# A Mamba-2 block with a feed-forward tail on 8 cores: decay rows spread from 128 zero-padded rows right behind the turned channels, scan products moved between gate projection and output products

**Trace summary.** How to read it: one execution, slowest core, us unless ns; L and a number is a source line. 1 busy time by engine, 2 the same in 40 slices (tenths; PEclk the granted TensorE clock), 3 DMA queues, 4 the chain that set the end, 5 groups by cost and what they waited for, 6 DMA issues and landing times.

```text
span 269.4 us, 5065 instructions; the slowest of 8 cores (266.8 to 269.4 us)
## 1 busy us (share of the span) xinstructions
PE 259.4 (96%) x1880; PEld 204.3 (76%) x1880; DVE 208.4 (77%) x534; ACT 131.9 (49%) x273; POOL 82.7 (31%) x129
## 2 busy tenths in 40 slices
PE   8798989999999999999999999999999999999995
PEld 6798989897787787878787878787878777545444
DVE  4234998999699779869895979698969898632594
ACT  2046456773764547253726363654457356521320
POOL 2025230242514232448334132425242702200250
PEclk9999999999999999999999999999999999999999
DMA  6999999999999999999999999999999998403301
GB/s 100 308 303 331 307 341 344 350 341 331 276 318 284 352 279 345 255 381 288 350 279 359 325 312 374 296 353 276 374 243 384 365 300 162 158 0 99 156 2 39
DMA packets 31047, 74.36 MB, mean 276 GB/s; under 512 B 19747, under 2 KB 20175, under 8 KB 24239
## 3 DMA queue, kind: packets, MB, share of 16 engines
q1 hardware_dynamic: 30727, 73.82, 90.7%
q0 software_dynamic: 144, 0.20, 0.2%
q10 hardware_dynamic: 152, 0.02, 0.0%
HBM read 69.33 MB, written 0.37 MB: 259 GB/s over the span
## 4 chain that ended last, share of the span: by engine, by line
PE 79%; DMA 9%; SPq 4%; DVE 3%; POOL 1%; issue 1%; ACT 1%; DVEq 0%; POOLq 0%; ACTq 0%
PE psG L1013 22%; PE psH L1013 20%; PE psO L1091 18%; DMA wq<-in_w 9%; PE psY L1063 6%; PE psS L1042 3%; PE psT L1054 3%; PE psH L1091 3%; SPq L295 1%; POOL gs L505 1%; PE psY L1178 1%; SPq L328 1%; SPq L325 1%; PE psS L1178 1%; PE psH L1236 1%
## 5 line engine op out<-in xcount | busy, mean ns | idle before, releaser
L1013 PE MATMUL psH<-hT,wq 128*128 128x128 f32 x576 | 67.5, 276 | 2.4 <-DMA wq<-in_w 2.4
L1013 PE MATMUL psG<-hT,wq 128*128 128x128 f32 x576 | 69.0, 278 | 0.0
L1013 PEld LDWEIGHTS psG<-hT,wq 128*128 128x128 f32 x576 | 65.7, 192 | 3.4 <-issue 3.2
L1013 PEld LDWEIGHTS psH<-hT,wq 128*128 128x128 f32 x576 | 65.7, 192 | 2.8 <-DMA wq<-in_w 1.4
L730 DVE SCALAR_TENSOR_TENSOR cv<-psH,cw,cv 128x127 f32<-128x127 f32 (+2 forms) x216 | 56.8, 337 | 2.2 <-ACT cv L518 2.2
L518 ACT ACTIVATE cv<-psH,cb,cw 128x128 f32<-128x128 f32 x72 | 27.1, 456 | 55.3 <-PE psH L1013 55.3
L1091 PE MATMUL psO<-wo,xn 128*128 128x512 f32 x112 | 51.1, 598 | 0.0
L745 DVE TENSOR_TENSOR_SCAN LM<-psS,keep_gt 128x512 f32<-128x512 f32 x32 | 37.2, 1202 | 0.0
L1091 PEld LDWEIGHTS psO<-wo,xn 128*128 128x128 f32 x112 | 20.1, 190 | 19.8 <-issue 14.0
L548 ACT ACTIVATE xn<-xg,ncol 128x128 f32<-128x128 f32 x64 | 20.3, 389 | 26.4 <-DVE xg L769 26.4
L398 POOL TENSOR_TENSOR sq<-sq 128x256 f32<-128x256 f32 x15 | 11.9, 792 | 66.9 <-ACT sq L554 66.9
(11 more groups left out here) (223 smaller groups left out, 253.7 us busy)
## 6 DMA issues: line engine op xcount, KB each, us to landing
wq<-in_w SPq DMA_DIRECT2D x36, 1024.0 KB, 14.4
wo<-out_w SPq DMA_DIRECT2D x16, 1024.0 KB, 13.6
raw<-w_gate_up SPq DMA_DIRECT2D x11, 512.0 KB, 15.8
raw<-w_down SPq DMA_DIRECT2D x4, 704.0 KB, 15.1
gu_s<-ws_dram SPq DMA_DIRECT2D x1, 1408.0 KB, 6.9
cwt<-cond_wt SPq DMA_DIRECT2D x4, 256.0 KB, 8.5
c2wt<-cond_wt SPq DMA_DIRECT2D x1, 1024.0 KB, 5.6
guT<-q_raw SPq DMA_TRANSPOSE x22, 14.1
```

Of the source, the lines that this page charges most:

```text
L1013: last = M(ps[:, t * P:(t + 1) * P], wq[i % W_SLOTS][:, k, t * P:(t + 1) * P], hT[:, k, :], start=k == 0, stop=k == KT - 1)
```

**Starting point.**

| what | before |
|---|---|
| time, median of 3 runs (lowest, highest) | 271.57 us (271.15, 272.73) |
| time of the profiled execution: span of its slowest core | 269.4 us (cores 266.8 to 269.4) |
| TensorE (PE) busy | 259.4 us, 96% |
| VectorE (DVE) busy | 208.4 us, 77% |
| ScalarE (ACT) busy | 131.9 us, 49% |
| granted TensorE clock | 1.000 of full speed on core 2 |
| chain that ended last: TensorE | 79% |
| longest wait of PE for a DMA | wq, 2.4 us in total |
| output products of a step, by the chain | 3.44 us, in a step with a sum of squares 3.54 us and 0.12 us for the sum |
| turned channels of a step, by the chain | 0.44 us |

**Reference program.**

```python
# h: hidden states after a linear layer with routed low-rank experts, 128 tokens x 512
proj = h @ in_proj_w.T                                   # gate 8192, conv channels 10240, dt 128
gate, hBC, dt = jnp.split(proj, [INTER, INTER + CONV_DIM], axis=-1)
hBC = jax.nn.silu(causal_conv4(hBC) + conv_b)            # 4 taps along the tokens
hs, Bx, Cx = jnp.split(hBC, [INTER, INTER + G * N], axis=-1)
A_dt = -jnp.exp(A_log) * softplus(dt + dt_bias)          # a decay for each token and head, 128 heads
Lmat = jnp.exp(segsum(A_dt))                             # 128 x 128 for each head
M = (Cx @ Bx.T)[head % 8] * Lmat
y = M @ (hs * dt) + D * hs                               # 64 channels a head
xg = y * jax.nn.silu(gate)
normed = xg * rsqrt(mean(xg * xg, groups of 1024) + eps) * norm_weight
x = x + normed @ out_proj_w.T
x = x + quantized_ffn(rmsnorm(linear_with_lora(x)))      # the tail, 512 -> 1376 -> 512
```

**Change tried.** The buffers `rows` and `pick` grow from 48 to 128 partitions; the added rows of `rows` are zeroed by VectorE at the start, and the load of the decay rows waits for that. TensorE does `spread(q + 1)` directly behind `turn_hs(q)`, and `scan_product(q)` behind the gate projection instead of ahead of it. VectorE does the scans of q + 1 ahead of the taps in even steps, and skip and gate behind the scales of the raw weights; ScalarE does gate and decay ahead of scaling and squares; GpSimd does the root of a group ahead of the squares.

```diff
-        pick = sb("pick", [PARTS * PICK, PICK], BF16)
+        pick = sb("pick", [P, PICK], BF16)
-        rows = sb("rows", [PARTS * PICK, QH, SEQ], BF16)
+        rows = sb("rows", [P, QH, SEQ], BF16)
...
             pool.wait_ge(seg_stored, 16)
+            pool.wait_ge(rows_zero, 1)
...
-                if q == EARLY:
+                if 2 <= q <= EARLY and q % 2 == 0:
                     group_root(q // 2 - 1)
                 if q < NQ - 1:
                     squares(q)
-                if 2 <= q < EARLY and q % 2 == 0:
-                    group_root(q // 2 - 1)
...
+                if q + 1 < NQ:
+                    gate_act(q + 1)
+                if q == NQ - 3:
+
+                    conv_act(NBC + NQ - 1)
+                if q + 1 < NQ and q % 2:
+                    decay(q + 1)
                 normed(q)
                 if q < NQ - 1:
                     squares(q)
-                if q + 1 < NQ:
-                    gate_act(q + 1)
...
+            V.memset(rows[:], 0.0).then_inc(rows_zero, 1)
...
-                if q == NQ - 2:
-                    scan(NQ - 1)
                 if q and q % 2 == 0:
-
                     decay_times_g(q)
+                if q < NQ - 1 and q % 2 == 0:
+                    scan(q + 1)
                 if 0 < q < NQ - 2:
                     taps(NBC + q + 1)
...
-                if q < NQ - 2:
+                if q < NQ - 1 and q % 2:
                     scan(q + 1)
-                if q == NQ - 2:
-                    decay_times_g(NQ - 1)
-                    mean_of_group(q // 2 - 1)
-                skip_and_gate(q)
...
                 if 2 <= q < NQ - 2 and q % 2 == 0:
                     mean_of_group(q // 2 - 1)
+                if q == NQ - 2:
+                    decay_times_g(NQ - 1)
+                    mean_of_group(q // 2 - 1)
+                skip_and_gate(q)
...
-                    M(psS[half][:], pick[:, q:q + 1].to_broadcast([PARTS * PICK, P]),
+                    M(psS[half][:], pick[:, q:q + 1].to_broadcast([P, P]),
                       rows[:, half * QH // 2:(half + 1) * QH // 2, :], start=True, stop=True).then_inc(seg_ready, 1)
...
             for q in range(NQ):
                 if q < NQ - 1:
                     turn_hs(q)
+                if q + 1 < NQ:
+                    spread(q + 1)
                 if q + 2 < NQ:
                     project_conv(NBC + q + 2, hs_index(q + 2))
                 if q + 1 < NQ:
-
-                    spread(q + 1)
-                if q == NQ - 2:
-
                     project_gate(q + 1)
                 if q == 0:
                     pe.wait_ge(dts_done, 1)
+                if 2 <= q < NQ - 2 and q % 2 == 0:
+
+                    pe.wait_ge(x_done, q + 1)
+                    sum_squares(q // 2 - 1)
                 if q < NQ - 1:
                     scan_product(q)
                 if q == NQ - 2:
                     sum_squares(q // 2 - 1)
+                    turn_hs(NQ - 1)
+                if q:
+                    out_product(q - 1, range(QT))
                 if q == NQ - 2:
-
-                    turn_hs(NQ - 1)
-                if q < NQ - 2:
-                    project_gate(q + 1)
-                if 2 <= q < NQ - 2 and q % 2 == 0:
-                    sum_squares(q // 2 - 1)
-                if q:
-                    if q == NQ - 2:
-                        out_product(q - 1, range(0, 2))
-                        scan_product(NQ - 1)
-                        out_product(q - 1, range(2, QT))
-                    else:
-                        out_product(q - 1, range(QT))
+                    scan_product(NQ - 1)
```

More of the change, by code:

```diff
@@ L234, in build @@
         seg_stored, rows_loaded, acc_loaded = sem("seg_stored"), sem("rows_loaded"), sem("acc_loaded")
+        rows_zero = sem("rows_zero")
         adapter_loaded, ws_stored, ws_loaded = sem("adapter_loaded"), sem("ws_stored"), sem("ws_loaded")
@@ L607, in _ @@
                     conv_act(NBC + q + 1)
-                normed(q)
-                if q < NQ - 1:
-                    squares(q)
                 if q + 1 < NQ:
@@ L617, in _ @@
                     decay(q + 1)
+                normed(q)
+                if q < NQ - 1:
+                    squares(q)
             act.wait_ge(conv_done, NBC + NQ)
@@ L655, in _ @@
             V.memset(wide_rt[:], 0.0).then_inc(rt_zero, 1)
+            V.memset(rows[:], 0.0).then_inc(rows_zero, 1)
             V.memset(ones[:], 1.0).then_inc(dve_consts, 1)
             dve.wait_ge(consts, 7)
-            V.tensor_tensor(pick[:], ident[0:PARTS * PICK, 0:PICK], ident[0:PARTS * PICK, PICK:2 * PICK], ALU.add
-                            ).then_inc(dve_consts, 1)
+            V.tensor_tensor(pick[:], ident[:, 0:PICK], ident[:, PICK:2 * PICK], ALU.add).then_inc(dve_consts, 1)
             for b in range(QH // 2):
@@ L663, in _ @@
             dve.wait_ge(dve_consts, 2)
-            V.tensor_tensor(pick[:], pick[:], ident[0:PARTS * PICK, 2 * PICK:3 * PICK], ALU.add).then_inc(dve_consts, 1)
+            V.tensor_tensor(pick[:], pick[:], ident[:, 2 * PICK:3 * PICK], ALU.add).then_inc(dve_consts, 1)
             logit = psS[0][:, 0:NE]
```

**Predicted.** The prediction took TensorE to bound the kernel from about 50 to 230 us. Savings of some 0.9 us in eight ordinary steps, 1.2 in six with sums and 0.2 at the loop's end, about 2.3 us, gave 269.3 us, range 267.6 to 272.4.

**Effect.** Run time went down by 1.1%.

The changed kernel takes 268.59 us (median of 5 runs, 268.04 to 269.10), the kernel before 271.57 us in the same session: 0.9893 of it, 95% interval 0.9858 to 0.9928. The prediction was 269.3 us.

A forecast was written before the change was run, and what follows sets the result against it.

The forecast's parts named there:

- TensorE sets the pace of the loop: From about 50 to 230 us TensorE's products run back to back without waits, so only a channel-loop step's TensorE cost counts.
- A switch between the whole array and a part of it costs 0.2 us: In TensorE's channel loop, changing how much of the array is used costs about 0.2 us, as 3.77 against 3.57 us.
- The spread with 128 rows takes 0.44 us, as zero rows cost nothing: Full-height spread between transposes and convolution projection: about 0.44 us expected instead of 0.54, with 3.57 us for the projection behind it.
- Clearing the longer buffer lies in idle time: At the kernel's start, the longer clear was expected to fall in idle time.
- The rival, that the 0.2 us behind the spread comes from its bf16 and not its height, 273.4 us: Channel loop: padding saves nothing, each step 0.1 to 0.2 us longer, kernel 273.4 us; slower by over 0.5% given 0.14.
- 0.1 to 0.12 us less in a plain step, 0.2 in one that also sums squares: Net saving per channel-loop step; eight ordinary and six sum-of-squares steps give some 0.9 + 1.2 us.
- 0.2 us more at the end of the loop: At the end of the channel loop, a further saving of 0.2 us beyond that of the steps.
- The total, 2.3 us less: Whole kernel: some 0.9 + 1.2 us from the steps and 0.2 from the loop's end, about 2.3 us saved.
- VectorE's slack absorbs the later gated outputs: In the channel loop VectorE gets scans earlier and gated outputs later; its slack, with 2.76 us idle for a transpose, should absorb that.

**Why the prediction was right, and where it was not.**

The cause of the gain is the padding of the decay rows to the full height of the array, so that the products that spread them over the partitions no longer break the run of whole-array products. With 48 rows or 64 instead of 128 and all else as changed, the kernel took 1.007 times the time of before (272.6 and 272.8 us beside 270.7); with 128 rows 0.989 (268.59 beside 271.57). The 12 steps of the channel loop from the third to the fourteenth take 154.6 us before, 156.3 with all changed but 48 rows, and 152.7 with 128, a difference of 3.6 us between the last two. In the old order, the padding alone gives 154.6 - 153.4 = 1.2 us there, and for the whole kernel 0.994, interval 0.989 to 0.999.

- **TensorE sets the pace of the loop: right for these 12 steps.** Its products stand back to back there before and after, and a step shrank by what its pieces lost. In the last two steps the chain that ended last now goes over VectorE and ScalarE, from 208.9 to 227.5 us.
- **A switch between the whole array and a part of it costs 0.2 us: right.** Projections take 3.57 us behind full products and 3.77 behind scan products (64 columns) or a spread of 48 or 64 rows, and output products 3.63 behind scan products against 3.44. The switch into a low spread costs another 0.1 us (0.54 against 0.43). For the spread this is shown by changing nothing but its height; for the scan products it is read from their neighbours alone, as no run changed their width. The pause goes with weight loads that no longer overlap: behind the convolution projection the gate projection's first load starts 0.11 us ahead of its first product, behind the scan products together with it. The Trainium skill, "TensorEngine Tiling (Array Packing)", Key Properties, says that changing the tiling mode drains TensorE. The traces agree, if a product of fewer rows or columns counts as such a change: about 0.1 us on the way in and 0.2 us on the way back, with 64 rows no better than 48.
- **The spread with 128 rows takes 0.44 us, as zero rows cost nothing: right.** It takes 0.43 us, and its record is 379 ns with 128 rows and 381 with 48. The Trainium skill, "TensorE: Matmul & The Clock Gate", Why this matters for your kernels, has a single product of 32 rows take the same time as one of 128; the traces here agree for 48 and 128. The working had one slip that cost nothing: it got the 0.21 us for 512 columns from a set of 2048 columns in four passes in 1.72 us, but that is the time of half a set, 1024 columns; with 2048 it would have come to half of 0.21.
- **Clearing the longer buffer lies in idle time: right.** The clear takes 0.48 us at 1.8 us, and the decay rows are loaded at 32 us, as before.
- **The rival, that the 0.2 us behind the spread comes from its bf16 and not its height, 273.4 us: this did not happen.** A bf16 spread of 128 rows has no pause behind it: the projection takes 3.57 us. With the padding taken out, the loss that this rival described was there: 12.97 us a step, and 1.9 us on the whole kernel.
- **0.1 to 0.12 us less in a plain step, 0.2 in one that also sums squares: right**, 12.78 to 12.66 and 12.99 to 12.79, 1.9 us over the 12 steps. The order adds to the padding only what the steps with a sum show: 12.90 with the padding alone, 12.79 with both, because the 0.1 us that output products lose behind a sum goes under in the pause behind the scan products. In plain steps it adds 0.01. Gate projection saves 0.2 and the output products pay it back.
- **0.2 us more at the end of the loop: wrong.** The last two turns of channels are 6.66 us apart against 6.58: the 0.3 us that spread and gate projection save there ended in a new wait of 0.3 us for GpSimd's sum of squares, and from the last turn to the last two output records there are 11.49 us, as before. With the padding alone, in the old order, the two turns are 6.28 us apart, so the saving is there and the new order gives it up again.
- **The total, 2.3 us less: in part luck.** The measured 3.0 us has an interval of 2.0 to 3.9 us. In the profiled executions, as means over the 8 cores, the span is 2.9 us shorter, and 1.9 of it are the 12 steps. The first two steps give nothing: without a late weight the first takes 9.13 us against 9.33, but over both the cores need 22.4 us before and after, with what they wait for weights. The other 1.0 us lies ahead of the loop, whose first turn starts at 44.4 us and not at 45.4. Of that, 0.3 us is the first spread with the gate projection behind it, which the sum had left out. The remaining 0.7 us is no more than what this start varies by: in the profiled executions of the six other kernels it lies at 44.8 to 46.5 us. So 1.9 + 0.3 = 2.2 us have a cause that is shown; that this is near the forecast 2.3 comes of one term left out in place of the one at the loop's end.
- **VectorE's slack absorbs the later gated outputs: right for the kernel as changed, but the reason given was too easy.** The slack suffices only in the new order of the other engines. With the padding and TensorE's order but the old loops elsewhere, the kernel took 1.023 times the time of before (277.3 us), and with only VectorE's skip and gate put back ahead of the taps of the last channels, the scales of the raw weights and the mean of a group it took 277 to 278 us beside 272.7, in two executions. The share of each of the other edits was not taken apart further.

**What to carry to other kernels.**

On a TensorE that runs back to back, look at the chain for equal groups of products that take longer behind one neighbour than behind another: here 0.2 us where whole-array products follow products that use part of the rows or columns. Pad the contraction with zeros to 128 rows where it costs only memory, and put the products that must stay narrow next to each other or next to another pause. When products move on the engine that sets the pace, move with them what frees their banks on the other engines: scan products that start 3.5 us later in each step, with the other engines in their old order, made the kernel 6.6 us slower (277.3 beside 270.7), where the change as a whole gains 3.0.

**What the runs showed that was not expected.**

- The two halves of the change have opposite signs apart: over the 12 steps, the order alone costs 1.7 us, the padding alone saves 1.2, and both together save 1.9. Padding is worth 1.2 us in the old order and 3.6 in the new one.
- A pause of 2.5 us is paid twice. With skip and gate put back ahead on VectorE, TensorE waited 2.5 us for a sum of squares near the loop's end. On core 5 it was busy for only 1.24 of 4 us, and the granted clock averaged 0.60 over the next 4 us, which is the lower of its two levels (1.2 GHz beside 2.4 GHz) for most of them; 8 output records took 4.99 us in place of 3.60. Seven of the eight cores lost 1.1 to 2.2 us in this way. On core 0, after the same wait, the clock stayed at 1.0 and they took 3.60 us.
